# A recommendation tower: eight one-hot tables in place of seven, ids spread by a repeating DMA

## What was changed

An eighth table of 1000 rows is looked up through a one-hot matrix, and 18 are gathered. The products that spread the ids, their `select` matrix and the float copies of the ids are gone. The ids of the first one-hot table come to all 128 partitions by a DMA of ScalarE's queue that reads one row of DRAM for every partition, those of the other seven (14 KB for each partition) by one DMA of SyncE's queue that stands behind the first two tables; the codes move to ScalarE's queue. VectorE compares six chunks, each in one tensor-scalar operation on the ids in SBUF, ScalarE makes the other two. TensorE's warm-up has 20 products in one piece, and the chunks of the gathered vectors are 4, 4, 4, 3, 2 and 2.

```diff
--- before.py
+++ after.py
@@ -38,16 +38,15 @@
 TABLES = 26
 VECTORS = TABLES + 1
 HOT_ROWS = 1000
-HOT = 7
+HOT = 8
 HOT_CHUNKS = 8
 HOT_P = HOT_ROWS // HOT_CHUNKS
-HOT_DVE = 5
+HOT_DVE = 6
 HOT_ACT = HOT_CHUNKS - HOT_DVE
-HOT_DVE_STEPS = ((0, 2), (2, HOT_DVE))
 GATHERED = TABLES - HOT
 DENSE = 0
 FIRST_HOT = 1 + GATHERED
-WARM_UP = (6, 5)
+WARM_UP = 20
 TILES = BATCH // P
 QUADS = 4
 ROWS = P // QUADS
@@ -64,10 +63,10 @@
 GPU = GPB * UNIT_BANKS
 UNITS = GROUPS // GPU
 CHUNK = BANK // P
-CHUNK_STARTS = (*range(0, FIRST_HOT - 2, CHUNK), FIRST_HOT - 2, FIRST_HOT)
+CHUNK_STARTS = (0, CHUNK, 2 * CHUNK, 3 * CHUNK, FIRST_HOT - 4, FIRST_HOT - 2, FIRST_HOT)
 CHUNKS = len(CHUNK_STARTS) - 1
 
-EARLY = CHUNKS + 2
+EARLY = HOT
 TRANSPOSES = ((0, 1, 2, 4, 4, 4), (0, 1, 2, 4, 6, 6), (0, 1, 2, 3, 4, 6))
 H1, H2 = 512, 256
 N1, N2 = H1 // P, H2 // P
@@ -121,9 +120,7 @@
             return ctx.enter_context(nc.semaphore(name))
 
         ids_sb = sb("ids_sb", [P, TILES, GATHERED], I32)
-        hot_ids_sb = sb("hot_ids_sb", [HOT, BATCH], I32)
-        hot_ids_r = sb("hot_ids_r", [P, BATCH], F32R)
-        select = sb("select", [P, HOT, HOT_P], F32R)
+        hot_ids_sb = sb("hot_ids_sb", [P, HOT, BATCH], I32)
         codes_sb = sb("codes_sb", [HOT_P, 2, HOT_CHUNKS])
         table = sb("table", [HOT_P, 2, HOT_CHUNKS * D])
         hi = sb("hi", [HOT_P, 2, HOT_CHUNKS * D], F32R)
@@ -150,15 +147,12 @@
         ps_m = psum("ps_m", [P, 2, BANK])
 
         ids_landed = sem("ids_landed")
+        first_hot_ids_landed = sem("first_hot_ids_landed")
         hot_ids_landed = sem("hot_ids_landed")
         codes_landed = sem("codes_landed")
         table_landed = [sem(f"table_landed_{i}") for i in range(2)]
-        hot_ids_ready = sem("hot_ids_ready")
-        hot_ids_zeroed = sem("hot_ids_zeroed")
-        select_ready = sem("select_ready")
         hi_ready = sem("hi_ready")
         lo_ready = sem("lo_ready")
-        ids_spread = sem("ids_spread")
         hot_dve = sem("hot_dve")
         hot_act = sem("hot_act")
         distances = sem("distances")
@@ -254,9 +248,10 @@
                 sp.dma_start(table[whole:HOT_P, i % 2, :], src[whole:HOT_P]).then_inc(table_landed[i % 2], 16)
 
             sp.dma_start(ids_sb[:], ids).then_inc(ids_landed, 16)
-            sp.dma_start(codes_sb[:], codes).then_inc(codes_landed, 16)
             load_table(0)
             load_table(1)
+            rest = hot_ids[1:HOT].rearrange("h b -> (h b)")[None, :].broadcast_to([P, (HOT - 1) * BATCH])
+            sp.dma_start(hot_ids_sb[:, 1:HOT, :].rearrange("p h b -> p (h b)"), rest).then_inc(hot_ids_landed, 16)
             sp.dma_start(rows[:, :, DENSE, :], r_dense_x.rearrange("(t p) d -> p t d", p=P)).then_inc(dense_landed, 16)
             for i in range(2, HOT):
                 load_table(i)
@@ -296,12 +291,6 @@
                 for _ in range(products):
                     pe.matmul(ps_t[:, 0, 0:P], h2[:, 0, :], h2[:, 1, :], start=True, stop=True)
 
-            def spread_ids(i):
-
-                for e in (1, 0):
-                    pe.matmul(ps_g[0:HOT_P, e, i % 2, :], select[:, i, :], hot_ids_r[:],
-                              start=True, stop=True).then_inc(ids_spread, 1)
-
             def look_up(i):
 
                 pe.wait_ge(hi_ready, i + 1)
@@ -311,10 +300,8 @@
                     if half is lo:
                         pe.wait_ge(lo_ready, i + 1)
                     for c in range(HOT_CHUNKS):
-                        if half is hi and c == 0:
-                            pe.wait_ge(hot_dve, i * 2 + 1)
-                        if half is hi and c == HOT_DVE_STEPS[1][0]:
-                            pe.wait_ge(hot_dve, i * 2 + 2)
+                        if half is hi and c < HOT_DVE:
+                            pe.wait_ge(hot_dve, i * HOT_DVE + c + 1)
                         if half is hi and c == HOT_DVE:
                             pe.wait_ge(hot_act, i + 1)
                         last = pe.matmul(ps_m[:, i % 2, :], half[:, i % 2, c * D:(c + 1) * D], onehot[:, i % 2, c, :],
@@ -343,22 +330,12 @@
                 last.then_inc(transposed, 1)
 
             pe.wait_ge(h2_zeroed, 1)
-            warm_up(WARM_UP[0])
-            pe.wait_ge(hot_ids_ready, 1)
-            pe.wait_ge(select_ready, 1)
-            spread_ids(0)
-            warm_up(WARM_UP[1])
-            spread_ids(1)
+            warm_up(WARM_UP)
             for i in range(HOT):
                 look_up(i)
-                if i + 2 < HOT:
-                    spread_ids(i + 2)
                 if i == 0:
                     pe.wait_ge(ident_ready, 1)
-                if i < CHUNKS:
-                    transpose_chunk(i)
-            for k in range(CHUNKS, EARLY):
-                transpose_chunk(k)
+                transpose_chunk(i)
             for t in range(TILES):
 
                 if t == TILES - 1:
@@ -461,22 +438,16 @@
                                 l3_row.rearrange("p (q g) -> p q g", q=GROUP)).then_inc(y_dve, 1)
 
             dve.memset(h2[:], 0.0).then_inc(h2_zeroed, 1)
-            dve.memset(hot_ids_r[:].bitcast(F32), 0.0).then_inc(hot_ids_zeroed, 1)
-            dve.wait_ge(ident_ready, 1)
-            dve.tensor_copy(select[:], ident[:, 0:HOT, None].broadcast_to([P, HOT, HOT_P])).then_inc(select_ready, 1)
             dve.memset(z[:, :, :, (QUADS - 1) * GROUPS:P], 0.0).then_inc(z_zeroed, 1)
-            dve.wait_ge(hot_ids_landed, 16)
-            dve.wait_ge(hot_ids_zeroed, 1)
-            dve.tensor_copy(hot_ids_r[0:HOT, :], hot_ids_sb[:]).then_inc(hot_ids_ready, 1)
             dve.wait_ge(codes_landed, 16)
+            dve.wait_ge(first_hot_ids_landed, 16)
             for i in range(HOT):
-                dve.wait_ge(ids_spread, 2 * i + 2)
+                if i == 1:
+                    dve.wait_ge(hot_ids_landed, 16)
                 if i >= 2:
                     dve.wait_ge(looked_up, i - 1)
-                for first, end in HOT_DVE_STEPS:
-                    shape = [HOT_P, end - first, BATCH]
-                    dve.tensor_tensor(onehot[:, i % 2, first:end, :], ps_g[0:HOT_P, 0, i % 2, None, :].broadcast_to(shape),
-                                      codes_sb[:, 0, first:end, None].broadcast_to(shape),
+                for c in range(HOT_DVE):
+                    dve.tensor_scalar(onehot[:, i % 2, c, :], hot_ids_sb[0:HOT_P, i, :], codes_sb[:, 0, c:c + 1], None,
                                       ALU.is_equal).then_inc(hot_dve, 1)
                 cut_lo(i)
                 if i >= 2 and i % 2 == 0:
@@ -486,7 +457,7 @@
             if (HOT - 1) % 2:
                 dve.wait_ge(looked_up, HOT)
                 move_hot(dve.tensor_copy, HOT - 1).then_inc(hot_xt_dve, 1)
-            move_chunks(range(CHUNKS, EARLY))
+            move_chunks(range(HOT - 1, EARLY))
             for t in range(TILES):
                 if t == TILES - 1:
                     move_y(t - 1)
@@ -531,20 +502,23 @@
                     act.wait_ge(looked_up, i - 1)
                 act.copy(hi[:, i % 2, :], table[:, i % 2, :]).then_inc(hi_ready, 1)
 
-            act.dma_start(hot_ids_sb[:], hot_ids).then_inc(hot_ids_landed, 16)
+            act.dma_start(hot_ids_sb[:, 0, :], hot_ids[0:1].broadcast_to([P, BATCH])).then_inc(first_hot_ids_landed, 16)
+            act.dma_start(codes_sb[:], codes).then_inc(codes_landed, 16)
 
             act.wait_ge(h2_zeroed, 1)
             act.activation(h1[:, 0, 0:1], h2[:, 0, 0:1], ACT.Abs)
             act.wait_ge(codes_landed, 16)
+            act.wait_ge(first_hot_ids_landed, 16)
             for i in range(HOT):
 
-                act.wait_ge(ids_spread, 2 * i + 1)
+                if i == 1:
+                    act.wait_ge(hot_ids_landed, 16)
                 if i >= 2:
                     act.wait_ge(looked_up, i - 1)
                 if i >= 1:
                     act.wait_ge(hot_act, i)
                 for c in range(HOT_ACT):
-                    last = act.activation(distance[:, c, :], ps_g[0:HOT_P, 1, i % 2, :], ACT.Abs,
+                    last = act.activation(distance[:, c, :], hot_ids_sb[0:HOT_P, i, :], ACT.Abs,
                                           bias=codes_sb[:, 1, HOT_DVE + c:HOT_DVE + c + 1])
                 last.then_inc(distances, 1)
                 cut_hi(i)
```

## What the kernel has to compute

```python
# 26 tables of 128 columns; 8 of them have 1000 rows, the others 1250, 12500 or 125000
e = jnp.stack([tbl_0[ids[:, 0]], ..., tbl_25[ids[:, 25]]], axis=1)      # 512 x 26 x 128
combined = jnp.concatenate([e, r_dense_x[:, None, :]], axis=1)          # 512 x 27 x 128
interact = jnp.einsum('bfd,bgd->bfg', combined, combined)
z = interact[:, TRIU_I, TRIU_J]                                         # 351 pairs of each sample
h = jnp.concatenate([z, r_dense_x], axis=1)                             # 512 x 479
h = jnp.maximum(h @ W_top1 + b_top1, 0.0)                               # 512
h = jnp.maximum(h @ W_top2 + b_top2, 0.0)                               # 256
y = h @ W_top3                                                          # 512 x 1
```

## Where the time went without the edit

| | before |
|---|---|
| time, median of 3 runs | 125.46 us (124.69 to 125.51) |
| span of the profiled execution | 123.7 us |
| granted TensorE clock, mean | 0.972 |
| busy: PE, DVE, ACT, POOL | 107.5, 81.2, 78.1, 77.1 us |
| chain that ended last | POOL 61% of the span, issue 19%, DVE 7%, PE 7%, DMA 2% |
| gathers (line 286), count and busy time | 76, 75.1 us |
| DMA | 10.88 MB in 5731 packets, mean 88 GB/s |

### One profiled run, no edit

The page is one execution under the profiler, slowest core; times in us unless marked ns, Lnnn a source line. Parts: engine busy times, 40 slices in busy tenths (PEclk is TensorE's granted clock), DMA queues, the critical chain, the costliest instruction groups (busy, mean ns, idle before and its releaser), DMA issues.

```text
span 123.7 us, 2085 instructions
## 1 busy us (share of the span) xinstructions
PE 107.5 (87%) x724; PEld 95.2 (77%) x724; DVE 81.2 (66%) x198; ACT 78.1 (63%) x197; POOL 77.1 (62%) x83
## 2 busy tenths in 40 slices
PE   6979999959999995739999979999939998787993
PEld 6938878838877884729998969998929996787790
DVE  6499999999884289683207997309995112899411
ACT  4499999989992489470137994328990141898031
POOL 6888787887787878787878777777878750000000
PEclk9999999999999999995899999999996799999999
DMA  2986547357992212121212121121112120000000
GB/s 49 296 176 208 156 114 209 111 145 209 368 323 54 66 42 70 44 62 44 64 42 68 44 58 48 53 58 50 56 42 66 42 72 0 0 0 0 5 0 1
DMA packets 5731, 10.88 MB, mean 88 GB/s; under 512 B 2341, under 2 KB 3365, under 8 KB 5592
## 3 DMA queue, kind: packets, MB, share of 16 engines
q1 hardware_dynamic: 3274, 5.74, 15.7%
q0 software_dynamic: 2432, 4.99, 15.3%
q10 hardware_dynamic: 14, 0.01, 0.1%
HBM read 10.73 MB, written 0.00 MB: 87 GB/s over the span
## 4 chain that ended last, share of the span: by engine, by line
POOL 61%; issue 19%; DVE 7%; PE 7%; DMA 2%; POOLq 1%; ACT 0%; DVEq 0%
POOL rows L286 59%; DVE z L224 7%; DMA rows<-tbl_dram,ids_sb 2%; PE ps_m L398 2%; PE ps_g L381 2%; PE ps_m L425 1%; PE ps_g L398 1%; POOL xt L280 1%; POOLq L113 1%; PE ps_m L328 1%; DVE z L455 1%; PE ps_t L342 0%; ACT h L579 0%; DVE y L460 0%; POOL ident L278 0%
## 5 line engine op out<-in xcount | busy, mean ns | idle before, releaser
L286 POOL DMA_INDIRECT rows<-tbl_dram,ids_sb x76 | 75.1, 988 | 23.0 <-issue 23.0
L224 DVE COPY z<-ps_g 32x56 f32<-32x56 f32 x128 | 32.4, 253 | 13.2 <-PE ps_g L381 11.5
L224 ACT COPY z<-ps_g 32x56 f32<-32x56 f32 (+1 forms) x128 | 32.6, 255 | 9.9 <-PE ps_g L381 8.2
L381 PE MATMUL ps_g<-xt 128*123 128x112 f32 x256 | 30.4, 274 | 1.7 <-DVE z L224 1.4
L381 PEld LDWEIGHTS ps_g<-xt 128*123 128x123 f32 x256 | 28.6, 188 | 3.3 <-DVE z L224 2.0
L478 DVE TENSOR_TENSOR onehot<-ps_g,codes_sb 125x1024 fp32r<-125x1024 f32 (+1 forms) x14 | 20.1, 1479 | 1.7 <-PE ps_g L302 1.7
L342 PE MATMUL ps_t<-ident,rows 128*128 128x128 f32 x80 | 12.7, 278 | 9.2 <-DMA rows<-tbl_dram,ids_sb 9.2
L342 PEld LDWEIGHTS ps_t<-ident,rows 128*128 128x128 f32 x80 | 9.3, 142 | 11.7 <-DMA rows<-tbl_dram,ids_sb 10.9
L320 PE MATMUL ps_m<-onehot,hi 125*128 125x512 f32 x56 | 15.2, 411 | 0.9 <-ACT hi L532 0.9
L547 ACT ACTIVATE distance<-ps_g,codes_sb 125x512 f32<-125x512 f32 x21 | 13.1, 714 | 1.9 <-PE ps_g L302 1.8
L320 PE MATMUL ps_m<-onehot,lo 125*128 125x512 f32 x56 | 13.9, 391 | 0.0
(11 more groups left out here) (36 smaller groups left out, 85.5 us busy)
## 6 DMA issues: line engine op xcount, KB each, us to landing
table<-tbl_dram SPq DMA_DIRECT2D x7, 448.0 KB
rows<-tbl_dram,ids_sb POOLq DMA_INDIRECT x76, 2.5
w1p_sb<-w_pairs_dram SPq DMA_DIRECT2D x1, 1024.0 KB, 6.7
w_sb<-w_dram SPq DMA_DIRECT2D x1, 512.0 KB, 7.7
table<-tbl_dram SPq DMA_DIRECT2D x7, 52.0 KB
rows<-r_dense_x_dram SPq DMA_DIRECT2D x1, 256.0 KB, 5.5
w1d_sb<-w_dense_dram SPq DMA_DIRECT2D x1, 256.0 KB, 4.2
ids_sb<-ids_dram SPq DMA_DIRECT2D x1, 38.0 KB, 1.8
```

Of the source, the lines that this page charges most:

```text
L224: last = copy(dst, src)
L286: pool.indirect_dma_start(out=rows[:, t, f, :], out_offset=None, in_=gathered_tables[f - 1], in_offset=bass.IndirectOffsetOnAxis(ap=ids_sb ...
L381: last = pe.matmul(ps_g[0:GRAM_ROWS, n % 2, g // GPB, at:at + GROUP * COLS], vectors[:, b * ROWS:b * ROWS + GRAM_ROWS], xt[:, b:b + GROUP, ...
```

## Timing with the edit

The edit cost 2.1% of the run time.

| | before | after |
|---|---|---|
| time, median | 125.4 us | 127.9 us |
| single executions | 124.7 to 125.5 us | 127.0 to 128.8 us |
| ratio | | 1.021 (1.017 to 1.025) |
| span of the profiled execution | 123.7 us | 127.0 us |
| gathers: count, busy | 76, 75.1 us | 72, 77.6 us |

A forecast was written before the change was run, and what follows sets the result against it. The prediction took GpSimd's gathers to bound the kernel: 125.5 us, less 5.0 for four gathers, plus 0.4 for an eighth subtraction and 2.5 for gathers held up, gives 123.4 us, 8 in 10 between 120.5 and 131.

The forecast's parts named there:

- eighth subtraction: On VectorE: one more subtraction from two SBUF tiles, for the added one-hot table, costs about 0.4 us.
- That gathers bound the kernel: On GpSimd: 76 gathers, each 0.94 us and 0.3 us of issue, fill it until the last one at 99.96.
- The sum: Whole kernel: 125.5 - 5.0 (four gathers) + 0.4 (subtraction) + 2.5 (gathers held up by comparisons) = 123.4 us.
- the term for the gathers held up: GpSimd beside VectorE: 48 comparisons from SBUF may hold gathers up as the subtraction does; 2.5 us, an estimate.
- TensorE's side: One-hot stage: table 1 starts 1 to 4 us late, a table takes about 4.3 us, stage ends near 44 us.
- little of TensorE's waits would be left over: TensorE's 9.2 us of waits for gathered rows take in the stage's 4 us; gathers 5 us earlier leave little.
- The strongest way to the other side: Per table, six comparisons and the subtraction block gather starts for some 3.3 us; 10 us or more back, about 130 us.

## Afterwards

### Why the prediction was wrong

The prediction was 123.4 us, faster; measured were 127.9 us, slower than before by 2.1%. It took the gathers of GpSimd as the bound, 5.0 us off for four of them, 0.4 us back for an eighth subtraction, and 2.5 us back for comparisons that hold gathers up.

**The main cause.** The comparisons moved from ids in PSUM to ids in SBUF, and in the fast form that they have there (0.41 us each) they hold up GpSimd's gathers, which are the chain that the end hangs on. The gathers' time over 0.945 us each rose from 3.3 us in all to 9.6 us, more than four gathers had saved (4 x 1.25 = 5.0 us). With 36 of the 48 comparisons left out, and all else of the change kept, it fell to 4.7 us, and the kernel took 124.2 us (125.7 us in the median of all its executions). With a second operand of every comparison in PSUM, it fell to 4.1 us, though the kernel took 134.1 us, as VectorE was slower. With only the way to the ids changed and seven tables kept, the kernel took 131.5 us; with only the eighth table, 123.4 us in two executions and 125.9 us in two others.

**The account.** The last gather started 2.9 us later than before: 5.0 us off for four gathers, 6.3 us on for those held up (9.6 - 3.3), 1.6 us on for a later first gather. TensorE's last wait for rows ended 4.1 us later, since it hangs on a gather of the fourth tile's middle, ahead of which only three of the four saved gathers lie: 6.3 + 1.6 - 3 x 1.25 = 4.15 us. Behind that wait the kernel after needs 0.8 us less up to the last tile's pair products: the kernel before waited 0.5 us more for the last rows and transposed one vector more. The span grew by 4.1 - 0.8 = 3.3 us; the medians differ by 2.5 us, and the profiled execution is the slowest of the kernel after.

**That gathers bound the kernel: right.** TensorE waited for gathered rows until the third tile's layers (96.6 us) and went on from there, 4.1 us later than before. The sum took all four saved gathers off the time, 5.0 us; at this wait three count, 3.75 us.

**The step that failed: the term for the gathers held up, 2.9 us with the eighth subtraction, measured 6.3 us.** The mechanism was named, and its size was a guess with no row behind it. Three patterns make up the 9.6 us, and all can be read in the timeline. A gather that starts in the middle of the comparisons waits for the one that runs, 0.15 to 0.3 us (1.25 us at 15.11 in place of 0.94); twelve did, 3.4 us in all, one of them 0.74 us late. A gather that starts in the last comparison loses to the subtraction behind it and takes 2.32 us, 1.4 us more; three did, 4.1 us. Five that started in a subtraction were 0.3 to 0.6 us late, 1.8 us in all; the rest is the first gather's (1.10 us). From 14.96 us to the end of VectorE's last subtraction at 44.2 us no gather went free, for six comparisons fill 2.5 us of the 4.1 us of a table, and the subtraction another 1.2 us. VectorE's operations were counted by their number, and not by the share of the time in which a gather can start freely.

**The step that was missing: the first gather, 1.6 us late.** The ids of the first one-hot table now come by a DMA of 256 KB on a second queue, issued at the same moment as the 36 KB that the first gather needs. These landed after 3.5 us in place of 1.8 us, and the first gather started at 4.53 in place of 2.96 us (between 4.57 and 5.74 us in the other traces with this order). With the 256 KB moved behind them on the same queue the first gather started at 2.95 us, and the kernel took 126.0 and 127.5 us in two executions, but 128.8 and 129.3 us in two others. The cause of the late start is shown; what it costs in time is not settled by these.

**TensorE's side: wrong in size, and of no consequence for the end.** Table 1's ids came 5.9 us late where 1 to 4 us were forecast (9.02 to 14.96 us, 12.0 us from issue to landing of 1.8 MB), a table then took 4.1 us where 4.3 us were forecast, and the look-ups ended at 48.5 us in place of 44 us, 2.0 us of that in a wait for a gathered chunk. The end didn't follow it: with table 1's comparisons 3.75 us earlier the kernel took 127.3 us, and its last gather was 0.76 us earlier, no more.

**What the gain could have been: overrated too.** Without the holding-up the sum would have given 120.9 us. With the eighth table alone the last gather did start 4.3 us earlier, but the time fell by only 2.0 us in two executions and not at all in two others, as TensorE then waited for no gathered row and had become the bound. The forecast had said that little of TensorE's waits would be left over, and did not put it in the sum.

**The strongest way to the other side: right in kind, wrong in form.** It said that no gather would start in a block of 3.3 us for each table, and 130 us. Gathers do get in between two comparisons, which is why the loss was 6.3 us and not 10 us or more.

The Trainium skill, SBUF — State Buffer, section "Who interferes with whom", says that VectorE and GpSimd share a pair of SBUF ports; that `tensor_scalar`, the comparison here, can run in a mode that uses them, and then whichever engine issues first keeps the other waiting for its whole instruction; and that a VectorE operation with two SBUF inputs contends with a GpSimd instruction that reads SBUF. The trace agrees that the two kinds of operation are the ones that hold gathers up: six comparisons from SBUF ran in 2.46 us and did, the same comparisons with a second operand in PSUM ran in 3.68 us and did not, and the subtractions did in every kernel. It agrees as well that the first to start holds up the other (start us, duration us):

```profile
5.93 0.95 POOL L281 DMA_INDIRECT rows<-tbl_dram,ids_sb  x1 [0.30 <-issue]
6.47 0.66 DVE L450 TENSOR_SCALAR onehot<-hot_ids_sb,codes_sb 125x512 fp32r<-125x512 int32 x1 [4.86 <-DMA codes_sb<-codes_dram]
```

The gather that had begun took its usual 0.95 us, and the comparison 0.66 us in place of 0.48. Yet the comparison was over at 7.13 us, 0.25 us behind the gather: it had waited for less than the whole gather. And the trace differs from a hold for the whole instruction where a gather gets in between two comparisons: in the row that starts at 14.96 us all six comparisons took 0.48 us each, although the gather of 15.11 ran among them until 16.36 us.

Open: which of a waiting gather and a following operation gets the ports is decided one way between two comparisons and the other way between a comparison and the subtraction, although each starts some 0.08 us before the operation ahead of it ends. The trace of the kernel after shows three cases, not why. A better order of VectorE's operations wasn't tried, and neither the longer warm-up of TensorE nor VectorE's sixth chunk was changed alone.

### What to carry to other kernels

Where indirect DMAs of GpSimd are the bound, a VectorE operation is judged by what it holds up and not by its own time: 48 comparisons in a form that is a third faster (0.41 in place of 0.61 us) made the gathers' extra time 9.6 us, and with the slower form, one operand in PSUM, it was 4.1 us. The slower form has its own price: the look-ups then ended 6.2 us later, and the kernel took 134.1 us. To size it, take the share of the stage in which such operations run, and count the gathers that will start in it, with the rows of a hold-up that the trace already has. And look at what is issued beside the first small DMA on the chain: 256 KB on another queue made 36 KB land 1.7 us later.

### What the runs showed of the hardware

- A gather (128 rows of 512 bytes) took 0.945 us and 0.3 us of issue, also with 338 GB/s of DMA traffic beside it. Held up by a subtraction, it ended 0.8 us behind the subtraction's end (22.74 and 23.56 us in the kernel after).
- One DMA that repeated 14 KB of DRAM into 128 partitions (1.8 MB) landed 12.0 us after its issue, behind two tables of 0.5 MB, and the 256 KB of dense vectors behind it after 12.6 us, where before they took 5.5 us.
- A gather that was under way held VectorE up too. A comparison from SBUF takes 0.48 us; started 0.51, 0.54 and 0.65 us behind a gather's start, the first of a row took 0.68, 0.66 and 0.54 us (three kernels).
- With the eighth table alone, TensorE's granted clock was 0.55 between 93.6 and 96.6 us, of the two levels (1.2 and 2.4 GHz) the lower one for most of it, though ahead of it TensorE had waited for only 0.66 and 0.28 us and had been busy for 1.96 of 2.6 us. In the kernels before and after, the same layers ran in part at the lower level (mean 0.70 from 92.5 to 98.2 us and from 96.6 to 102.3 us), behind a wait of 2.2 us for rows. The trace with the eighth table alone has a second such stretch (0.50 between 114.5 and 117.7 us). Its span was 124.0 us at a mean clock of 0.972; other executions of it had 122.4 us at 0.986 and 120.8 us at 1.0, 1.6 us less for each step.
